# A broadcast row of constants loaded behind the weights, two first loads on ScalarE's queue, and other orders in the prologue of a gated attention and expert layer

## What was changed

The load of the broadcast row (`rows`, 45 KB over 128 partitions: gates, routing bias and tables) moves from GpSimd's queue to the end of the first loads on the queue of SyncE. The loads of the first context columns and of the first half of the query weights move from SyncE's queue to ScalarE's, as its first two instructions. On GpSimd the fills that need no loaded data stand right after the first rstd, and the two copies of loaded constants after the split of expert 2. On ScalarE the tanh of the gates moves behind the exponentials of group 2, and the first copy of v between the two halves of the exponentials of group 0. On DVE four xn steps come ahead of the first reciprocals, the second reciprocal of group 0 goes between the heads of group 1, and in the loop the two reciprocals of group g + 3 stand on either side of a copy of k.

```diff
--- before.py
+++ after.py
@@ -233,8 +233,6 @@
 
             sp.dma_start(x_sb[:, 0:2, :], x[:, 0:2, :]).then_inc(in_x0, 16)
             load_w("k", wkT, 0)
-            sp.dma_start(ctx_sb[:, 0:2 * P], ctxT[:, 0:2 * P]).then_inc(in_ctx0, 16)
-            load_w("q", wqT, 0)
             load_w("k", wkT, 1)
             load_w("q", wqT, 1)
             sp.dma_start(x_sb[:, 2:B, :], x[:, 2:B, :]).then_inc(in_x, 16)
@@ -246,6 +244,7 @@
             sp.dma_start(wo_sb[:], woT).then_inc(in_wo, 16)
             sp.dma_start(router_sb[:], routerT).then_inc(in_router, 16)
             sp.dma_start(before_sb[:], before).then_inc(in_before, 16)
+            sp.dma_start(rows_sb[:], rows.partition_broadcast(P)).then_inc(in_rows, 16)
 
             def load_expert(e):
                 if 2 <= e < EXPERTS - 1:
@@ -673,6 +672,8 @@
         @block.scalar
         def _(act):
 
+            act.dma_start(ctx_sb[:, 0:2 * P], ctxT[:, 0:2 * P]).then_inc(in_ctx0, 16)
+            act.dma_start(w_raw["q"][:, 0:512], wqT[:, 0:512]).then_inc(in_w["q"][0], 16)
             act.wait_ge(warm_ready, 1)
             act.activation(act_scratch[:], warm[:, 0:1], ACT.Exp)
 
@@ -742,15 +743,12 @@
             split_hi("v", 0)
             copy_first(kT, 2, 3)
             split_hi("v", 1)
-            act.wait_ge(in_rows, 16)
-            act.activation(tanh_g[:], gates, ACT.Tanh).then_inc(tanh_ready, 1)
             copy_first(qT, 2, 4)
             act.wait_ge(k_done, 4)
             act.copy(qT[:, 6:8, :].rearrange("p c t -> p (c t)"), proj_bank["k"][:]).then_inc(k_free, 1)
             exps(0, 0, 0)
+            copy_v(0, 0)
             exps(0, 0, 1)
-
-            copy_v(0, 0)
             exps(1, 1, 0)
             copy_pt(0, 0)
             copy_v(0, 1)
@@ -758,6 +756,8 @@
             xT_hi_part(2, range(2, 6), misc)
             xT_hi_part(3, range(6, B), proj_bank["q"])
             exps(2, 2, 0)
+            act.wait_ge(in_rows, 16)
+            act.activation(tanh_g[:], gates, ACT.Tanh).then_inc(tanh_ready, 1)
             exps(2, 2, 1)
 
             for p in range(0, PAIRS - 1):
@@ -1090,12 +1090,11 @@
             run(steps, 4)
 
             mask_max(0, 0, 0)
+            run(steps, 4)
             recips(0, 0, (0,))
             copy_v(0, 0)
-            run(steps, 3)
-            recips(0, 0, (1,))
-
-            mask_max(1, 0, 1)
+
+            mask_max(1, 0, 1, after(5, recips, 0, 0, (1,)))
             finish(steps)
             recips(1, 1, (0,))
             copy_pt(0, 0)
@@ -1118,8 +1117,9 @@
                 copy_o(g + 1, 1)
                 if p:
                     x2_lo(p - 1)
-                recips(g + 3, 3)
+                recips(g + 3, 3, (0,))
                 copy_k(p + 1, 1)
+                recips(g + 3, 3, (1,))
 
                 copy_pt(g + 2, 2)
                 mask_max(g + 4, p + 1, 0, choose_steps(p - 1) if p else iter(()))
@@ -1328,7 +1328,7 @@
                     pool.indirect_dma_start(out=xs, out_offset=bass.IndirectOffsetOnAxis(ap=slot[:, b, k:k + 1], axis=0),
                                             in_=xrow[:, b, k, :], in_offset=None).then_inc(scattered[b >= SEEN], 16)
 
-            def constants():
+            def fills():
 
                 pool.memset(pad[:, :, 0:P], 0.0).then_inc(pad_ready, 1)
                 pool.memset(pad[:, :, P:].bitcast(I32), NOWHERE).then_inc(pad_ready, 1)
@@ -1337,22 +1337,24 @@
                 pool.iota(partition_i[:], [[0, 1]], base=0, channel_multiplier=1).then_inc(partition_ready, 1)
                 pool.memset(none[:], 0.0).then_inc(none_ready, 1)
                 pool.memset(ones_bf[:], 1.0).then_inc(const_ready, 1)
+                pool.wait_ge(partition_ready, 1)
+                pool.tensor_copy(partition_f[:], partition_i[:]).then_inc(partition_ready, 1)
+
+            def loaded_constants():
+
                 pool.wait_ge(in_before, 16)
                 pool.tensor_copy(before_bf[:], before_sb[:]).then_inc(const_ready, 1)
                 pool.wait_ge(in_rows, 16)
                 pool.tensor_copy(hotsum[:], base_row).then_inc(hotsum_ready, 1)
-                pool.wait_ge(partition_ready, 1)
-                pool.tensor_copy(partition_f[:], partition_i[:]).then_inc(partition_ready, 1)
 
             pool.dma_start(ident_sb[:], ident).then_inc(in_ident, 16)
-            pool.dma_start(rows_sb[:], rows.partition_broadcast(P)).then_inc(in_rows, 16)
             pool.memset(minus_half[:], -0.5).then_inc(half_ready, 1)
             pool.wait_ge(half_ready, 1)
             rstd_first(range(2))
+            fills()
             split_lo("k", 1)
             split_lo("v", 0)
             split_lo("v", 1)
-            constants()
             rstd_first(range(2, B))
             normalise(0, 0)
             pool.wait_ge(in_ctx, 16)
@@ -1362,6 +1364,7 @@
             split_expert(1)
             normalise(2, 2)
             split_expert(2)
+            loaded_constants()
             for p in range(0, PAIRS - 1):
                 normalise(4 * p + 3, 3)
                 if p < PAIRS - 2:
```

## What the kernel has to compute

```python
def layer(x, ctx, mask, g_xattn, g_ffn, Wq, Wk, Wv, Wo, ...):      # 8 batches, 128 tokens, width 128
    # gated cross-attention, 16 heads of 64
    n = layernorm(x)
    qh, kh, vh = heads(n @ Wq.T), heads(ctx @ Wk.T), heads(ctx @ Wv.T)
    probs = softmax(qh @ kh.T + mask)
    x = x + tanh(g_xattn) * (merge(probs @ vh) @ Wo.T)
    # gated mixture of experts: one shared, 8 routed (2 per token), inner width 256
    n = layernorm(x)
    shared = (silu(n @ shared_gate.T) * (n @ shared_up.T)) @ shared_down.T
    score, idx = top_k(sigmoid(n @ router_w.T + routing_bias), 2)
    w = scatter(idx, score / sum(score))                            # 8 weights per token, 2 not zero
    routed = sum over e of w[e] * ((silu(n @ gate_w[e]) * (n @ up_w[e])) @ down_w[e])
    return x + tanh(g_ffn) * (shared + routed)
```

## Where the time went without the edit

| | |
|---|---|
| median of 3 runs | 192.67 us (190.51 to 193.06) |
| profiled execution, its own time / span | 191.36 us / 189.6 us |
| busy over the span | PE 87%, DVE 69%, POOL 59%, ACT 57% |
| PE busy, 0 to 10 / 10 to 20 / 20 to 29 us | 6.53 / 8.90 / 6.88 us |
| PE busy, 29 to 40 / 40 to 60 us | 9.53 of 11.00 / 20.00 of 20.00 us |
| POOL busy, 0 to 10 / 10 to 20 / 20 to 29 / 29 to 40 us | 2.70 / 8.32 / 7.54 / 9.79 us |
| granted TensorE clock | 0.984 over the span; 1.00 in each stretch up to 150 us |

### Its profile

The page is one execution under the profiler, slowest core; times in us unless marked ns, Lnnn a source line. Parts: engine busy times, 40 slices in busy tenths (PEclk is TensorE's granted clock), DMA queues, the critical chain, the costliest instruction groups (busy, mean ns, idle before and its releaser), DMA issues.

```text
span 189.6 us, 4679 instructions
## 1 busy us (share of the span) xinstructions
PE 164.8 (87%) x1426; PEld 140.6 (74%) x1426; DVE 131.0 (69%) x609; ACT 107.3 (57%) x399; POOL 111.1 (59%) x146
## 2 busy tenths in 40 slices
PE   7589779699999899999899999889969999999500
PEld 7478558698879898879898879679748887887400
DVE  1387999565978586786686789978755665663225
ACT  3376889546787447688258687304335665663100
POOL 4059888844796825876606877575434666565300
PEclk9999999999999999999999999999999999999985
DMA  5899983540000000001000000013023322221063
GB/s 165 249 391 395 383 326 143 226 164 0 17 2 5 12 2 3 28 19 42 0 3 0 18 16 30 6 54 86 29 59 75 82 63 77 56 65 33 0 216 118
DMA packets 10984, 17.35 MB, mean 92 GB/s; under 512 B 1947, under 2 KB 6817, under 8 KB 10832
## 3 DMA queue, kind: packets, MB, share of 16 engines
q1 hardware_dynamic: 9072, 14.02, 22.0%
q0 software_dynamic: 1312, 2.25, 3.9%
q10 hardware_dynamic: 576, 0.79, 1.1%
HBM read 9.99 MB, written 7.51 MB: 92 GB/s over the span
## 4 chain that ended last, share of the span: by engine, by line
PE 66%; DVE 11%; DMA 9%; issue 4%; ACT 4%; POOL 3%; SPq 1%; POOLq 0%; DVEq 0%; ACTq 0%
PE misc L394 8%; PE o_bank L383 7%; PE pt L641 6%; PE s_even L358 6%; PE pt L368 5%; DMA wq_raw<-wqT 3%; PE proj_q L315 3%; DVE probs L907 3%; PE proj_k L315 2%; PE proj_q L317 2%; PE proj_q L316 2%; PE pt L630 2%; DMA probs<-ys 2%; PE proj_k L316 2%; PE proj_k L317 2%
## 5 line engine op out<-in xcount | busy, mean ns | idle before, releaser
L700 ACT ACTIVATE probs<-probs,negmax 128x128 f32<-128x128 f32 x128 | 49.9, 392 | 9.2 <-DVE negmax L907 9.2
L1298 POOL TENSOR_TENSOR probs<-probs,rinv 128x512 f32<-128x512 f32 x32 | 33.2, 1049 | 26.0 <-DVE rinv L921 25.8
L1403 POOL DMA_INDIRECT ys<-probsT,xg x23 | 22.6, 983 | 18.8 <-issue 10.3
L700 ACT ACTIVATION_READ_ACCUMULATOR probs<-probs,negmax 128x1 f32 x128 | 24.1, 188 | 0.0
L907 DVE CUSTOM_DVE_ANT_0 probs<-s_even,mask 128x128 f32<-128x128 f32 x64 | 17.8, 278 | 4.5 <-issue 4.5
L358 PE MATMUL s_even<-kT,qT 64*128 64x128 f32 x128 | 18.4, 284 | 2.8 <-issue 2.8
L1328 POOL DMA_INDIRECT xs<-xrow,slot x16 | 16.3, 1018 | 7.8 <-issue 4.0
L358 PEld LDWEIGHTS s_even<-kT,qT 64*128 64x128 f32 x128 | 15.4, 187 | 5.1 <-issue 4.4
L358 PE MATMUL s_odd<-kT,qT 64*128 64x128 f32 x128 | 18.5, 285 | 0.0
L907 DVE CUSTOM_DVE_ANT_0 probs<-s_odd,mask 128x128 f32<-128x128 f32 x64 | 18.0, 281 | 0.0
L691 ACT COPY qT<-proj_q 128x512 f32<-128x512 f32 x12 | 7.1, 588 | 19.3 <-PE proj_q L317 19.2
(11 more groups left out here) (270 smaller groups left out, 458.2 us busy)
## 6 DMA issues: line engine op xcount, KB each, us to landing
xs<-pad SPq DMA_DIRECT2D x5, 858.0 KB, 5.5
xg<-xs SPq DMA_DIRECT2D x23, 66.0 KB, 2.0
down_sb<-down SPq DMA_DIRECT2D x1, 1152.0 KB, 7.8
gu_raw<-gu SPq DMA_DIRECT2D x3, 256.0 KB, 6.6
wk_raw<-wkT SPq DMA_DIRECT2D x2, 256.0 KB, 4.8
wq_raw<-wqT SPq DMA_DIRECT2D x2, 256.0 KB, 6.5
mask<-mask SPq DMA_DIRECT2D x8, 64.0 KB, 2.1
wv_raw<-wvT SPq DMA_DIRECT2D x2, 256.0 KB, 6.9
```

What stands on the lines that cost most here:

```text
L700: e = act.activation(probs[:, r, l, :], probs[:, r, l, :], ACT.Exp, bias=negmax[:, r, l:l + 1], scale=-1.0, accum_out=rowsum[:, r, l:l + 1])
L1298: pool.tensor_tensor(quad, quad, rinv[:, r, 4 * u:4 * u + 4].unsqueeze(2).to_broadcast([P, 4, P]), ALU.mult).then_inc(norm_done, 1)
L1403: pool.indirect_dma_start(out=ys, out_offset=bass.IndirectOffsetOnAxis(ap=xg[n % IN_FLIGHT][:, P:P + 1].bitcast(U32), axis=0), in_=y_sb[n ...
```

## Timing with the edit

New time over old: 0.9738, so faster.

The changed kernel takes 187.28 us (median of 10 runs, 186.71 to 188.04); the kernel before, timed beside it, takes 192.53 us (median of 10, 190.51 to 193.32). The ratio is 0.9738, with a 95% interval of 0.9702 to 0.9775: 4.3 to 5.7 us off. The profiled executions take 186.71 and 191.36 us, with spans of 184.9 and 189.6 us.

What follows compares the result with a forecast made beforehand. Loads and the operand chain bound the kernel up to the first scores, TensorE from 29 us on. Terms of 2.0 and 1.8 us sum to 3.8 us off 192.67, giving 188.9 us, range 186.4 to 191.5.

Steps and rivals of the forecast that it cites:

- earlier query weights: Prologue: weights land before 6.5 us, the key projection then limits, and about 2.0 of TensorE's 2.27 us idle are won.
- new orders: Prologue: earlier fills, rstd and copy of v, less a delayed first reciprocal; they overlap and count 1.8 us.
- The step that failed: From 29 us on TensorE sets the pace, so the loop carries on all 3.8 us won before it.
- the way to the other side: Prologue: key weights a microsecond late, delayed reciprocal holding back normalisation, GpSimd still the limit; ends at 193.5 us.
- The early fills: GpSimd, prologue: the fills ahead of rstd fit into its idle 5.38 us before 10.46.
- the earlier rstd: GpSimd, prologue: rstd, which starts at 18.36, can start about 2.1 us sooner.
- the earlier copy of v: ScalarE, prologue: copy one group of exponentials earlier takes away most of TensorE's 1.41 us wait before 20.80.
- The four xn steps ahead of the first reciprocal: Vector engine, prologue: doing these steps first costs it about 0.8 us there.

Runs made afterwards that it cites:

- the split alone: Kernel before with only the loop's second reciprocal of group g + 3 moved behind the copy of k: 189.26 us, ratio 0.9895.

## Afterwards

### Why the prediction was right about the time and wrong about its sum

The forecast was 188.9 us (186.4 to 191.5), by two terms in the prologue: 2.0 us from earlier query weights and 1.8 us from new orders. Measured: 187.28 us, against 192.53 before.

**The main cause was not in the forecast.** About half of the gain comes from one line in the loop: the two reciprocals of group g + 3 no longer stand together ahead of a copy of k. The second of them waits for ScalarE's last exponentials (1.48 us idle on DVE up to 35.7 us), and the copy of k behind it is what TensorE's next scores need. In the kernel before, TensorE lost 1.47, 0.68 and 0.68 us to it, once in each pass of the loop. With this line alone the kernel took 189.26 us against 191.59, and 2.8 us of waits went from TensorE's list. With all of the change but this line it took 189.51 us, and the 2.8 us were back, although the prologue was the changed one. In measured times that is 2.0 us (1.0 to 3.0) by itself and about 2.8 us on top of the rest; the traces give 3.02 us for it, of 5.33 us gained up to group 12.

**The step that failed.** The prediction said that the change acts only before 29 us, and that from there on TensorE sets the pace, so that the loop only carries on what the prologue wins. It took this from busy shares: 20.00 of 20.00 us from 40 to 60 us, 9.53 of 11.00 from 29 to 40. The missing 1.47 us of the second stretch is exactly the first of the three waits; the other two, before the scores at 63.9 and 91.6 us, lie behind the stretches looked at. The first stood in the trace as "issue", a wait whose releaser the view did not find; and the diff has a line of that place. The prediction did not put the two together.

**Earlier query weights: right mechanism, size 1.26 instead of 2.0 us in the trace.** The prediction blamed the broadcast in flight and the place in the queue together. Moved alone, the broadcast gave a cast of the query weights at 6.52 instead of 8.48 us, first scores 1.45 us sooner, and 190.15 us against 192.02. In the changed kernel TensorE's wait for the query projection fell from 2.27 to 0.33 us, but the projection starts 1.49 us sooner, not 2.0: the key projection ahead of it starts 0.24 us late, and TensorE then waits for the copy of its result. Behind the projection 0.23 us more is lost, with two new waits of 0.18 and 0.17 us, which leaves 1.26 us.

**The two loads on ScalarE's queue are not shown to help.** Moved alone they gave 190.95 us against 191.59 (the interval touches no change). The first key weights then come later: in the four traces with the two loads on ScalarE's queue they were cast at 4.61 to 5.40 us, in the four without at 3.92 to 4.36. With all three loads moved and the orders as before the kernel took 191.41 us, against 190.15 with the broadcast alone on the same chip (nine of its ten runs took longer than seven of those nine), and its first scores stood at 14.10 us. So the way to the other side that the prediction named, key weights a microsecond late, is real (1.04 us there), and went with the loss of half or more of what the broadcast's move wins. In that trace TensorE also ran the key projection at half rate, which is part of the lateness there. Whether the changed kernel would be faster with these two loads left on SyncE's queue was not run.

**New orders: right mechanism, size 1.05 instead of 1.8 us in the trace.** Group 0 to group 3 takes 15.01 us before and 13.96 us after, and 14.00 us with the orders alone, which took 190.04 us against 191.59 (1.2 to 2.6 us off). The early fills, the earlier rstd and the earlier copy of v all came as forecast: rstd starts 3.27 us sooner, of which 1.26 is the earlier start, so 2.0 against 2.1 forecast. Two waits of TensorE are gone, 1.41 us for that copy and 1.30 us for xn. The four xn steps ahead of the first reciprocal, put at a cost of 0.8 us, cost nothing: that reciprocal starts 4.92 us after the first scores before and 4.94 after, since the vector engine was waiting there for exponentials (1.29 us). What the sum left out are three new waits, in which TensorE comes to the transposes before GpSimd has the normalised probabilities. The first row is of the kernel before, the others of the changed one (the wait given as "issue" ends when GpSimd's normalisation of group 1, started at 23.88 us, is half done):

```profile
25.74 0.66 PE L321 MATMUL misc<-ident_sb,xn 128*128 128x128 f32 x4 [1.30 <-DVE xn L876]
```
```profile
20.91 0.66 PE L367 MATMUL pt<-ident_sb,probs 128*128 128x128 f32 x4 [0.75 <-POOL probs L1298]
...
25.02 0.63 PE L367 MATMUL pt<-ident_sb,probs 128*128 128x128 f32 x4 [0.53 <-issue]
...
25.97 0.66 PE L367 MATMUL pt<-ident_sb,probs 128*128 128x128 f32 x4 [0.33 <-POOL probs L1298]
```

Gone are 2.71 us and new are 1.61 us: 1.10 us net, where the trace has 1.05.

**The terms add up.** Before the first scores 1.26, groups 0 to 3 1.05, loop 3.02 us: 5.33 us. Of these, 0.63 us is lost again in the expert blocks and the tail; all kernels here took 97.65 to 98.59 us from group 12 to the end, so this is not put down to the change. The forecast's two terms, 3.8 us in all, came to 2.3 us in the traces and to 2.2 us (1.2 to 3.2) in the measured times. How the 2.2 us divide is less sure: the orders alone gave 1.9 us (1.2 to 2.6), which leaves little for the loads, and the first scores, at 12.60 us here, stood at 12.68 and 14.10 us in two other traces with the same loads. That the time fell into the range is luck: a term of 2 to 3 us that the prediction put at nothing outweighed 1.5 us by which its two terms were too large.

### What to carry to other kernels

When one engine serves several others in a fixed order, look in every pass of the loop for an instruction that waits long and has behind it one that the bottleneck needs. Here, moving the waiting one behind took the whole 2.8 us of waits off TensorE, and its own remaining wait (0.77 us) held up nothing there. An idle time marked "issue" ahead of a matmul that reads a copied operand is to be traced to that copy before it is taken as free. A small broadcast load can hold up large loads beside it, so it belongs behind those that the start depends on. A load moved to the head of a second queue can make the first load of the other queue later, so each move is to be timed by itself.

### What the runs showed of the hardware

- A broadcast of 45 KB on GpSimd's queue slowed the loads beside it. Between 4.5 and 6.8 us, with it in flight, the DMA rate was 152 and 158 GB/s, and 204 and 331 with the row moved alone; in the changed kernel a dip stands where the row now travels (244 GB/s at 11.3 us, against 398 before). The Trainium skill, page "DMA: Bandwidth & Descriptors", section "Why small descriptors are slow (HBM only)", gives a fixed cost to every packet on its way from HBM. The traces do not bear this out as the cause: without the broadcast, GpSimd's queue has 32 packets instead of 64, so that it went there as 32 packets of about 1.4 KB; on SyncE's queue it went as 128 packets of 360 bytes (those under 512 bytes rise from 672 to 800), and the dip was smaller. No run here parts what is left, such as all packets reading one place, or the queue that it was issued on.

- The vector engine's step of xn takes far longer beside a GpSimd operation. The first of those at 19.77 us in the kernel before took 1.06 us by itself; GpSimd's normalisation ran beside it (19.70, 1.04 us long) and ended 0.09 us ahead of it:

```profile
19.70 1.04 POOL L1298 TENSOR_TENSOR probs<-probs,rinv 128x512 f32<-128x512 f32 x1
19.77 1.57 DVE L876 TENSOR_SCALAR xn<-x_sb,moments,rstd 128x128 f32<-128x128 f32 x3 [0.24 <-POOL rstd L1279]
```

  In the changed kernel four of them took 1.11 us together, while GpSimd was idle:

```profile
16.50 1.11 DVE L876 TENSOR_SCALAR xn<-x_sb,moments,rstd 128x128 f32<-128x128 f32 x4 [0.27 <-POOL rstd L1279]
```

  All six took 4.2 us before and 2.1 us after; with the orders alone they took 2.1 us, and with the broadcast row alone 4.2 us. The Trainium skill, page "SBUF — State Buffer", section "Who interferes with whom", says that the two engines share a pair of ports that one of them holds for a whole instruction. This trace agrees. It may be a second reason, beside the earlier fills, why TensorE's wait of 1.30 us for xn went; no run parts the two.

- TensorE's rate early in the kernel differs between runs. With the orders alone the granted clock fell to 0.50 (1.2 GHz) after 2.62 us of idle time, while the trace of the kernel before kept 1.00 (2.4 GHz) after 2.27 us. With all loads moved, and with two on ScalarE's queue, the key projection ran with starts 0.21 us apart instead of 0.11 after idle times of 1.45 and 0.99 us, though the granted clock is given as 1.00 there. With the broadcast row alone and with the split alone it began so too, for about 1 us, after only 0.1 us of idle time; in the changed kernel it ran at 0.11 after 1.26 us. So the idle time just ahead does not decide it alone. The Trainium skill, page "TensorE: Matmul & The Clock Gate", section "What's actually happening", has the clock pass all or half of its pulses by how busy the engine has been, and the moment of the step vary between runs. The two rates agree with it; if they are the clock's two levels here, the clock column misses the step in this early stretch.
